# Two 3x3 convolutions and a block filter: the weight stage folded into the first steps

### Which function is being tuned?

```python
def _L0_conv_ref(x, w1, b1, w2, b2):        # x: (16, 16, 512, 512) f32
    out = _conv2d_same(x, w1, b1)           # 3x3, 16 -> 16 channels
    out = jax.nn.relu(out)
    out = _conv2d_same(out, w2, b2)
    return out + x

def _L1_conv_ref(x):
    x_left = jnp.pad(x[..., :W - 1], ((0, 0), (0, 0), (0, 0), (1, 0)))
    xc = x - x_left
    In_max = jnp.abs(xc).max()
    x1 = part_quant1(xc, In_max, BIT, en=1)     # round to a power-of-two step
    ...
    rr = ...        # of image 0 alone: 8x8 blocks, each channel fitted by channels 0 and 1
    return rr + x_left
```

### What was edited?

`weights_stage` is gone. The loads of the weights, the clearing of their tiles, the zero matmuls that open the PSUM banks, the masks and the biases are now issued by the programs of `main_stage` "a", between the work of the first steps. The tiles for the taps lie in `fy`, a buffer that is otherwise used only late. SyncE loads x of step 0 first, then half of the taps of conv1 for even steps, x of step 1, half of those for odd steps; the other halves and bias1 go out on ScalarE's queue. The taps of conv2 and bias2 go out on SyncE's queue in its first two loop turns. VectorE makes the sets in the order of `SETS`, with a count (`w_ready`) that the first convolution of each set waits for: three before its loop, two more in turn 1, one in turn 2, two in turn 6. GpSimd, not VectorE, clears the edges of the tiles and makes the masks by `affine_select` in place of four small DMA copies. TensorE runs `WARM` = 16 more zero matmuls.

```diff
-        weights_stage(p, w1, b1, w2, b2)
+        p.w1, p.b1, p.w2, p.b2 = w1, b1, w2, b2
         main_stage(p, "a", None)
...
+SETS = [(1, "f", 0), (1, "n", 1), (1, "n", 0), (2, "f", 0), (2, "n", 0), (2, "n", 1), (1, "f", 1), (2, "f", 1)]
+WARM = 16
...
+    def load_taps(eng, c, q, part=slice(None)):
+        w = p.w1 if c == 1 else p.w2
+        at = place(q, 0) * C
+        moves = [(taps(c, q)[rows_in(c, q, r), :, place(q, o0) * C:place(q, o0) * C + (o1 - o0 + 1) * C],
+                  w[:, :, 1 - r + o0:2 - r + o1, :].rearrange("i k y o -> i k (y o)")) for r, o0, o1 in runs(q)]
+        moves.append((self_taps(c, q)[rows_in(c, q, 0), :, at:at + C], w[:, :, 1, :]))
+        for to, of in moves[part]:
+            eng.dma_start(to, of).then_inc(taps_in[c, q], 16)
...
         with only_if(sp, flag):
-            for s in range(XAHEAD):
-                load_x(STEPS[s])
+            load_x(STEPS[0])
+            if flag is None:
+                sp.wait_ge(cleared, 1)
+                load_taps(sp, 1, 0, slice(0, None, 2))
+            load_x(STEPS[1])
+            if flag is None:
+                sp.wait_ge(cleared, 2)
+                load_taps(sp, 1, 1, slice(0, None, 2))
             sp.wait_ge(edges, 1)
             for t in range(N + LAG + 2):
                 if t + XAHEAD < N:
                     load_x(STEPS[t + XAHEAD])
+                if flag is None and t < 2:
+                    sp.wait_ge(cleared, 3 + t)
+                    load_taps(sp, 2, t)
+                if flag is None and t == 0:
+                    of = p.b2.rearrange("(c a) -> c a", a=1)
+                    sp.dma_start(p.bias2[0:INNER, 2:3], of.broadcast_to([C, 6])).then_inc(bias2_in, 16)
+                    of = p.b2.rearrange("(a c) -> a c", a=1)
+                    sp.dma_start(p.bias2[INNER:128, 2:3], of.broadcast_to([2, C])).then_inc(bias2_in, 16)
...
         with only_if(pool, flag):
+            if flag is None:
+                nc.gpsimd.memset(zero[:, :].bitcast(F32), 0.0).then_inc(zeroed, 1)
...
+            for t in (xh, xl, hh, hl):
+                for at in range(0, TW, PITCH):
+                    nc.gpsimd.memset(t[:, :, at:at + 16].bitcast(F32), 0.0)
+            nc.gpsimd.memset(yt[:, :, :, 0:1], 0.0).then_inc(edges, 1)
             pool.wait_ge(edges, 1)
             low(0)
+            nc.gpsimd.memset(rt[:, :, :], 0.0).then_inc(edges, 1)
+            pool.wait_ge(edges, 2)
...
         with only_if(act, flag):
+            if flag is None:
+                of = p.b1.rearrange("(a c) -> a c", a=1)
+                act.dma_start(p.bias1[:, 2:3], of.broadcast_to([8, C])).then_inc(bias1_in, 16)
+                act.wait_ge(cleared, 1)
+                load_taps(act, 1, 0, slice(1, None, 2))
             act.wait_ge(edges, 1)
             high(0)
+            if flag is None:
+                act.wait_ge(bits_set, 8)
+                act.wait_ge(bias1_in, 16)
             start1(STEPS[0])
+            if flag is None:
+                act.wait_ge(cleared, 2)
+                load_taps(act, 1, 1, slice(1, None, 2))
             for t in range(N + LAG):
                 u = t - LAG
+                if flag is None and u == 0:
+                    act.wait_ge(bias2_set, 4)
+                    act.wait_ge(bits_set, 8 + WARM)
...
+                if flag is None and t == 0:
+                    act.wait_ge(bias1_set, 4)
                 if t + 1 < N:
                     start1(STEPS[t + 1])
...
         def conv(P, bank, slot, high, low, c, u, done):
             kind = "f" if u.first else "n"
+            if flag is None and u.s in (0, 1, 2, TILES):
+                pe.wait_ge(w_ready, SETS.index((c, kind, u.q)) + 1)
...
         with only_if(pe, flag):
+            if flag is None:
+                pe.wait_ge(zeroed, 1)
+                for i in range(4):
+                    nc.tensor.matmul(P1[:, i, :], zero[:, 0:128], zero[:, :], start=True, stop=True).then_inc(bits_set, 1)
+                    nc.tensor.matmul(P2[:, i, :], zero[:, 0:128], zero[:, :], start=True, stop=True).then_inc(bits_set, 1)
+                for i in range(WARM):
+                    nc.tensor.matmul(P2[:, i % 4, :], zero[:, 0:128], zero[:, :], start=True, stop=True
+                                     ).then_inc(bits_set, 1)
+            pe.wait_ge(edges, 1)
...
+        def weights(c, kind, q):
+            t, wh, wl = taps(c, q), p.wh[c, kind, q], p.wl[c, kind, q]
+            dve.wait_ge(taps_in[c, q], 16 * tap_loads(q))
+            if kind == "f":
+                w_link(nc.vector.tensor_tensor(out=self_taps(c, q), in0=self_taps(c, q), in1=t, op=ALU.add))
+                t = self_taps(c, q)
+            if c == 1:
+                w_link(nc.vector.tensor_copy(wh[:, :, :], t))
+                nc.vector.tensor_tensor(out=wl[:, :, :], in0=t, in1=wh[:, :, :].bitcast(F32), op=ALU.subtract
+                                        ).then_inc(w_ready, 1)
+                return
...
         with only_if(dve, flag):
-            for t in (xh, xl, hh, hl):
-                for at in range(0, TW, PITCH):
-                    nc.vector.memset(t[:, :, at:at + 16].bitcast(F32), 0.0)
-            nc.vector.memset(yt[:, :, :, 0:1], 0.0)
-            nc.vector.memset(rt[:, :, :], 0.0)
+            if flag is None:
+                for c, q in taps_in:
+                    nc.vector.memset(taps(c, q), 0.0)
+                    nc.vector.memset(self_taps(c, q), 0.0).then_inc(cleared, 1)
+                for c, kind, q in SETS[0:2]:
+                    weights(c, kind, q)
+                biases(p.bias1, bias1_in, 16, bias1_set)
+                weights(*SETS[2])
...
                 chunk_sums(t)
+                if flag is None and t == 1:
+                    biases(p.bias2, bias2_in, 32, bias2_set)
+                    weights(*SETS[3])
+                    weights(*SETS[4])
+                if flag is None and t == 2:
+                    weights(*SETS[5])
+                if flag is None and t == 6:
+                    weights(*SETS[6])
+                    weights(*SETS[7])
```

More of the change, by code:

```diff
@@ L178, in build @@
         main_stage(p, "b", p.flag[0:1, 0:1])
[L181 to L325, removed]
-            dve.wait_ge(summed, 8)
-            for bias in (p.bias1, p.bias2):
-                for q in (0, 1):
-                    nc.vector.tensor_tensor(out=bias[:, q:q + 1], in0=bias[:, 2:3], in1=bias[:, q:q + 1],
-                                            op=ALU.subtract).then_inc(summed, 1)
-            dve.wait_ge(bits_set, 4)
@@ new lines, with groups, rows_in, place @@
+SETS = [(1, "f", 0), (1, "n", 1), (1, "n", 0), (2, "f", 0), (2, "n", 0), (2, "n", 1), (1, "f", 1), (2, "f", 1)]
+WARM = 16
+def groups(q):
+    return ((E, 6), (O, 7)) if q else ((O, 7), (E, 6))
+def rows_in(c, q, r):
+    (top, _), (bottom, _) = groups(q)
+    if r == 0:
+        return top
+    if r == 7:
+        return bottom
+    return slice(r - 1, INNER, 6) if c == 1 else slice((r - 1) * C, r * C)
+def place(q, r):
+    (_, top), (_, bottom) = groups(q)
+    return top if r == 0 else bottom if r == 7 else r - 1
@@ L334, in main_stage, with runs, tap_loads @@
+def runs(q):
+    for r in range(8):
+        outs = [o for o in (r - 1, r, r + 1) if 0 <= o <= 7 and (r, o) != (0, 0)]
+        run = [outs[0]]
+        for o in outs[1:] + [None]:
+            if o is not None and place(q, o) == place(q, run[-1]) + 1:
+                run.append(o)
+                continue
+            yield r, run[0], run[-1]
+            run = [o]
+def tap_loads(q):
+    return len(list(runs(q))) + 1
 def main_stage(p, tag, flag):
@@ L377, in main_stage @@
     fy = sb("fy", [128, 2, 2, 1024])
+    zero = sb("zero", [128, W], F32R)
     edges = sem("edges")
+    once = sem if flag is None else str
+    cleared = once("taps_cleared")
+    zeroed = once("zeroed")
+    bits_set = once("bits_set")
+    masks = once("masks")
+    parts_set = sem("parts_set")
+    taps_in = {(c, q): once(f"taps{c}{q}_in") for c in (1, 2) for q in (0, 1)}
+    bias1_in = once("bias1_in")
+    bias2_in = once("bias2_in")
+    bias1_set = once("bias1_set")
+    bias2_set = once("bias2_set")
+    w_links = once("w_links")
+    w_ready = once("w_ready")
     x_in = [sem(f"x_in{i}") for i in range(XR)]
@@ L431, in main_stage, with taps, self_taps @@
     block = stage.enter_context(nc.Block())
+    def taps(c, q):
+        return fy[:, c - 1, q, 0:3 * 128].rearrange("p (k m) -> p k m", k=3)
+    def self_taps(c, q):
+        return fy[:, c - 1, q, W:W + 3 * 128].rearrange("p (k m) -> p k m", k=3)
+    def load_taps(eng, c, q, part=slice(None)):
[6 more added lines that the diff above has]
+            eng.dma_start(to, of).then_inc(taps_in[c, q], 16)
     def data(t, slot):
@@ L661, in _ @@
         with only_if(pool, flag):
+            if flag is None:
+                nc.gpsimd.memset(zero[:, :].bitcast(F32), 0.0).then_inc(zeroed, 1)
+                nc.gpsimd.memset(p.keep[:, :], 1.0).then_inc(masks, 1)
```

(50 more changed lines are left out.)

### Where does the old version spend its time?

The page is one execution under the profiler, slowest core; times in us unless marked ns, Lnnn a source line. Parts: engine busy times, 40 slices in busy tenths (PEclk is TensorE's granted clock), DMA queues, the critical chain, the costliest instruction groups (busy, mean ns, idle before and its releaser), DMA issues. The chain is left out here.

```text
span 5081.8 us, 61221 instructions
## 1 busy us (share of the span) xinstructions
PE 4939.9 (97%) x21032; PEld 3971.7 (78%) x21032; DVE 4356.8 (86%) x3631; ACT 2629.8 (52%) x2481; POOL 2959.6 (58%) x1088
## 2 busy tenths in 40 slices
PE   6999999999999999899999999999999999999998
PEld 5787777878787877677788888888888888888886
DVE  4678888898889888999878888888888888888876
ACT  3455555555555555555555555555555555555553
POOL 2244444444444446677767666676766666667665
PEclk8999999999999999999999999999999999999999
DMA  3576666666665656666678888888888888888864
GB/s 97 150 184 176 176 175 157 160 154 162 158 158 149 163 143 170 167 174 170 171 225 249 265 256 257 260 261 253 258 263 258 253 261 254 261 259 250 264 175 129
DMA packets 675321, 1032.48 MB, mean 203 GB/s; under 512 B 207034, under 2 KB 272570, under 8 KB 675002
## 3 DMA queue, kind: packets, MB, share of 16 engines
q1 hardware_dynamic: 673184, 1028.34, 71.8%
q10 hardware_dynamic: 1818, 0.14, 0.0%
HBM read 546.32 MB, written 403.88 MB: 187 GB/s over the span
## 5 line engine op out<-in xcount | busy, mean ns | idle before, releaser
L648 POOL TENSOR_TENSOR xl_a<-xt_a,xh_a 128x1024 fp32r<-128x1024 f32 x584 | 1465.3, 2509 | 1998.3 <-ACT xh_a L703 1990.8
L781 PE MATMUL P<-xh_a,w1hn 128*128 128x512 f32 x3456 | 1375.0, 398 | 74.9 <-ACT P L711 70.7
L960 DVE TENSOR_TENSOR diff_a<-yt_a 128x1024 f32<-128x1024 f32 x584 | 1365.5, 2338 | 70.3 <-DMA d_scratch<-diff_a 67.8
L781 PE MATMUL P<-hh_a,w2hn 128*128 128x512 f32 x3456 | 1369.2, 396 | 8.7 <-DMA hl_a<-hl_a 4.9
L783 PE MATMUL P<-xl_a,w1hn 128*128 128x512 f32 x3456 | 1371.0, 397 | 0.0
L785 PE MATMUL P<-hh_a,w2ln 128*128 128x512 f32 x3456 | 1369.7, 396 | 0.0
L785 PE MATMUL P<-xh_a,w1ln 128*128 128x512 f32 x3456 | 1367.1, 396 | 0.0
L783 PE MATMUL P<-hl_a,w2hn 128*128 128x512 f32 x3456 | 1365.5, 395 | 0.0
L711 ACT ACTIVATE P<-P,bias,keep 128x1024 f32<-128x1024 f32 x576 | 677.6, 1176 | 1271.4 <-PE P L785 912.2
L658 POOL TENSOR_TENSOR ot_a<-yt_a,rt_a 128x1024 f32<-128x1024 f32 x365 | 1199.1, 3285 | 104.1 <-DVE yt_a L952 103.8
L720 ACT ACTIVATE P<-P,bias,keep 128x1024 f32<-128x1024 f32 x576 | 678.0, 1177 | 1067.9 <-PE P L785 1067.9
(11 more groups left out here) (114 smaller groups left out, 1694.1 us busy)
## 6 DMA issues: line engine op xcount, KB each, us to landing
xt_a<-in_x SPq DMA_DIRECT2D x1168, 192.0 KB, 3.4
out<-ot_a SPq DMA_DIRECT2D x730, 192.0 KB, 2.8
fy_a<-y_scratch SPq DMA_DIRECT2D x96, 1024.0 KB, 5.8
out<-fy_a SPq DMA_DIRECT2D x96, 1024.0 KB, 5.4
y_scratch<-yt_a SPq DMA_DIRECT2D x438, 192.0 KB, 2.7
xt_a<-in_x SPq DMA_DIRECT2D x1168, 64.0 KB, 3.1
rt_a<-rr_scratch SPq DMA_DIRECT2D x365, 192.0 KB, 3.3
hh_a<-hh_a SPq DMA_DIRECT2D x576, 66.0 KB, 2.4
```

The costliest lines, as they stand in the source:

```text
L648: nc.gpsimd.tensor_tensor(out=data(xl, s % 2), in0=xt[:, s % XR, :, :], in1=data(xh, s % 2).bitcast(F32), op=ALU.subtract).then_inc(x_spli ...
L781: nc.tensor.matmul(out, wh[:, k, :], high[:, slot, at:at + W], start=False, stop=False, skip_group_check=True)
L960: nc.vector.tensor_tensor(out=diff[:, d, :, :], in0=yt[:, i, :, 1:W + 1], in1=yt[:, i, :, 0:W], op=ALU.subtract).then_inc(y_diff, 1)
```

### How long did it take before?

| | |
|---|---|
| time, median of 3 (lowest to highest) | 5077.2 us (5072.47 to 5080.62) |
| the profiled execution: its time, its span | 5085.51 us, 5081.8 us |
| PE busy, share of the span | 4939.9 us, 97% |
| DVE busy | 4356.8 us, 86% |
| GpSimd (POOL) busy | 2959.6 us, 58% |
| ACT busy | 2629.8 us, 52% |
| granted TensorE clock, share of full | 0.99 |

### What was predicted before the run?

TensorE was taken to set the pace once running, so only the ramp before it could shrink: 29 to 30 us gained at the first conv2, less about 2, some 27. Predicted 5050 us, range 5043 to 5060.

### Did it help?

The kernel needs nearly the same time, 0.46% less.

The changed kernel takes 5054.27 us (median of 5 runs, 5053.35 to 5057.0), against 5077.2 before: a ratio of 0.9954, 95% interval 0.9944 to 0.9965, so 18 to 28 us less. The span of the profiled execution is 5051.6 us (before 5081.8; that execution, at 5085.51 us, lay above the timed runs of before, so the two spans differ by more than the medians do).

The account below looks back on a forecast made before the run.

Parts of the forecast that it names:

- What is won at the ramp reaches the end one for one: Ramp before TensorE sets the pace: TensorE works 10.00 of every 10 us from 70 us, so gains there reach the end.
- The x path (load, high part, low part of x) is ready near 11: Start to first conv1: x leaves at about 1 us, then 9.9 us to the matmul; it moves forward about 33 us.
- The second conv1 follows 7.5 us after the first: Ramp: second conv1 needs twelve more loads, bias1 and a seed; estimated at 18.5, 7.5 us after the first, 8.1 before.
- The first seam copies: SyncE's queue in the ramp: the copies leave near 35 and land near 38, behind small loads and x tiles.
- a queue of 24 small loads and three x tiles: SyncE ahead of the first seam copies: 24 small loads take 16 us, three x tiles about 2.5 us each.
- The first conv2 comes at 38 or 39: End of the ramp: 35 by the earlier spacing of 23.9 us, slipping to about 38 or 39, against 68.41 before.
- Two microseconds go to clock dips and to the late weight sets of step 6: Loss taken off the gain: about 2 us for clock dips in gaps and VectorE's late weight sets at step 6.
- Some 27 us in all, about 5050 us: Whole kernel: gain 29 to 30 us less about 2, some 27; predicted 5050 us, faster by over 0.2% at 0.91.

### Why was the prediction right?

The main cause: the making of the weights was a serial stage of 34 us in which TensorE did nothing but eight zero matmuls, and it now runs beside the x load and the first steps. The first conv2 starts at 41.38 us in place of 68.41, and from there on the run is as long as it was, within what the runs resolve; the kernel takes 22.9 us less (5077.2 to 5054.27). Loading x first with the stage kept moved the first conv2 by 0.9 us only (to 67.55; 5073.37 us); folding the stage in, with all eight sets made ahead of the loop, moved it to 49.27 (5060.12 us); making each set, and issuing its loads, shortly before its first user brought the other 7.9 us. Without the extra zeros the first conv2 came at 40.99 (5049.1 us): they were no part of it.

Point by point:

- *What is won at the ramp reaches the end one for one.* It held within what the runs resolve. From the first conv2 to the end of the last matmul the profiled executions took 4995.8 us before (68.41 to 5064.22), 4992.4 after (41.38 to 5033.75), and between 4984.7 and 4995.8 in the four other kernels, in no order with the ramp. The last matmul in each timeline, first before, then after:

```profile
5063.82 0.40 PE L785 MATMUL P<-hh_a,w2ln 128*128 128x512 f32 x1
```

```profile
5033.35 0.40 PE L756 MATMUL P<-hh_a,w2ln 128*128 128x512 f32 x1
```

  With x first and the stage kept, all sets ahead of the loop, no extra zeros, and masks by memsets, the first conv2 moved forward by 0.9, 19.1, 27.4 and 29.3 us, and the median by 3.2, 16.5, 27.5 and 22.8. The ramp's 27.0 us lie inside the 18 to 28 of the timed runs, whose medians differ by 22.9; it can't be told from these runs whether the 4 us between are noise.
- *The x path (load, high part, low part of x) is ready near 11, so the first conv1 moves by 33 us.* This term was mis-sized: 15.03, a gain of 29.5. The forecast took the x path of before, 9.9 us, and gave GpSimd's new work no price. GpSimd stood idle for 7.98 us ahead of its first affine_select, with no releaser; the edges and the low part of x stood behind it, and ScalarE, ready with its table at 7.80, waited 3.42 us for those edges. With memsets in place of the affine_selects ScalarE waited for nothing but x, and the first conv1 came at 12.34: the low part, now GpSimd's first operation that is not a memset, started at 9.74, 1.4 us after its input was done. That first operation started between 9.10 and 9.74 in all four kernels that fold the stage in, whichever it was; why, no run shows. In the kernel before no such wait shows: GpSimd's first operation there, the low part at 42.03, followed right on the high part of x.
- *The second conv1 follows 7.5 us after the first.* 22.56 less 15.03 is 7.53.
- *The first seam copies (rows of the hidden tile that conv2 takes) leave SyncE near 35, land near 38.* They left at 35.55 and 36.19, with 2.4 to 3.2 us to landing. The estimate of a queue of 24 small loads and three x tiles ahead of them held; twelve of the loads took 7.63 us.
- *The first conv2 comes at 38 or 39.* It came at 41.38, since another chain ended last. VectorE's bias2 and weights of conv2 stood ahead of the second hidden tile's low part. Two of these operations took 2.24 and 3.05 us beside an operation of GpSimd, where in the kernel with masks by memsets, with GpSimd idle, they took 0.23 and 0.86; the forecast had no term for this. The timeline of the kernel after:

```profile
24.47 2.41 POOL L584 TENSOR_TENSOR xl_a<-xt_a,xh_a 128x1024 fp32r<-128x1024 f32 x1 [5.72 <-ACT xh_a L656]
...
24.73 2.24 DVE L985 TENSOR_TENSOR bias<-bias,keep 128x1 f32<-128x1 f32 x2
...
29.88 3.05 DVE L975 TENSOR_TENSOR w2ln<-fy_a,w2hn 128x96 fp32r<-128x96 f32 x3
...
30.22 2.52 POOL L584 TENSOR_TENSOR xl_a<-xt_a,xh_a 128x1024 fp32r<-128x1024 f32 x1 [3.34 <-ACT xh_a L656]
...
33.02 1.21 DVE L950 SCALAR_TENSOR_TENSOR hl_a<-P,hh_a 128x1024 fp32r<-128x1024 f32 x1
...
34.32 1.18 ACT L664 ACTIVATE P<-P,bias,keep 128x1024 f32<-128x1024 f32 x1 [4.18 <-DVE hl_a L950]
...
35.55 0.50 PE L752 MATMUL P<-xh_a,w1hn 128*128 128x512 f32 x1 [2.81 <-ACT P L664]
```

  The bank of PSUM for the fourth conv1 comes free with the low part of 33.02, so that conv1 starts at 35.55 after 2.81 us of idling, and soon runs at the lower level of the clock (0.83 of full in the window from 30 to 40). The Trainium skill, "SBUF — State Buffer", section "Who interferes with whom", says that a VectorE instruction with two SBUF inputs contends with a GpSimd instruction that reads SBUF; the traces agree, with 3.05 against 0.86 us and 2.24 against 0.23.
- *Two microseconds go to clock dips and to the late weight sets of step 6.* The dips are there, but inside the ramp: the first conv1 ran its first nine matmuls at the low level (0.43 us apart), after 6.09 us of idling, and the fourth took 5.83 us up to the first conv2 where it took 4.30 before, so some 1.5 us. The late sets cost nothing that shows: TensorE was busy 10.00 of 10 us in every window from 40 to 80.
- *Some 27 us in all, about 5050 us.* The sign and the mechanism held; that the ramp came to just 27.0 us was in part luck. Up to the first conv2 the forecast had 29 to 30 us, from which it took 2 for dips and late sets. The dip of the fourth conv1 took about 1.5 of them and the late sets none; what else was lost up to 41.38 fits VectorE's slow operations, which stood in no term. The late start of the first conv1 cost little, since the seam copies could not have been earlier: with masks by memsets the fourth conv1 began at 31.17, TensorE then waited 3.50 us for a seam copy, and the kernel took 5053.75 us, much the same as with the late start.

### What carries over to other kernels?

A set-up stage that stands whole ahead of the first useful instruction is time in which the bottleneck engine does nothing; here it was 34 us. Moving one load out of it gained next to nothing (0.9 us of 27), while making each piece shortly before its first user gained 27. The price is the order within each queue: small loads of 0.64 us each delayed whatever stood behind them, so count the queue up to the first transfer that the steady loop needs, as well as the path to the first matmul. The new work can also fall beside another engine's and slow down: two operations of VectorE grew by 4.2 us together here. Filling TensorE's idle time with zeros bought nothing here, where 6 us of idling followed.

### What did the runs show of the hardware?

GpSimd's first operation other than a memset started late with nothing to wait for: 7.98, 7.88 and 7.75 us of idle time before the affine_select in the changed kernel, without the extra zeros, and with all sets ahead of the loop. Where a tensor_tensor came first it started 1.4 us after its input was done (masks by memsets, 8.36 to 9.74) and 3.3 us after (x first with the stage kept, 37.90 to 41.19). It happens again further on, before and after the first PARTITION_ALL_REDUCE. The timeline of the kernel after:

```profile
122.44 1.05 ACT L656 ACTIVATE xh_a<-xt_a 128x1024 fp32r<-128x1024 f32 x1
...
123.82 0.38 POOL L622 PARTITION_ALL_REDUCE guess_a<-guess_a  x1 [6.25 <-issue]
...
124.23 0.15 DVE L136 TENSOR_SCALAR sc_a<-guess_a 128x1 f32<-128x1 f32 x1 [5.58 <-POOL guess_a L622]
...
131.80 4.73 POOL L584 TENSOR_TENSOR xl_a<-xt_a,xh_a 128x1024 fp32r<-128x1024 f32 x2 [7.60 <-issue]
...
134.32 0.47 PE L752 MATMUL P<-xh_a,w1hn 128*128 128x512 f32 x1 [4.62 <-POOL xl_a L584]
```

VectorE stands idle for 5.58 us until the reduction is made, and the low part of x behind it starts 7.60 us after the reduction, though its high part was done at 123.49. TensorE pays 4.62 us for it, the one wait for GpSimd after the ramp; before the change these figures were 5.27, 7.48 and 4.18. The last reduction shows 5.84 us of idle time, but 3.8 of them pass before VectorE has made its input. The Trainium skill, "GPSIMD Engine Reference", section "Instruction dispatch", says that the first call of a freshly loaded kernel pays a code load of about 6 us with no visible instruction; these rows show waits of that kind, some of about that size and some shorter, and nothing that names their cause.

TensorE's clock was at its lower level, or fell to it within a few matmuls (0.43 us from one to the next, where 0.23 is usual), after each of these gaps in the ramp: 2.81 and 6.09 us after the change, 3.50 with the masks by memsets, 9.96 without the extra zeros. A gap of 1.54 us, with the masks by memsets, left it at 0.23.
